# Linear attention and routed experts: exponential table after the last value copy, earlier queries, twelve wide tiles

## The diff under test

It does six things.
1. ACT loads the exponential table after its last copy of values, not between the copies. The square roots of the third chunk come before the copy of batch 3.
2. The values of batches 11, 13 and 15 are copied by DVE (`V_BY_DVE`). `choose` runs in two pieces instead of three; the exponential for alpha comes after that of the first keys.
3. The last two key projections (batches 14 and 15) stand ahead of `tokens`, which comes after batch 9. The queries of batches 0 and 1 are projected before the last four `keys_values`, and their features stand ahead of the last two `mask_kv`. `owners` moves into expert step 1 and the first load of the step words into step 10 of the attention loop.
4. In the loop `project_q(j+1)` stands behind `num(j-1)`, `out_project` ahead of `second`, and the denominators are ACT's.
5. `EARLY` is 20, so that twelve tiles are wide; 27 tiles are gathered before the first scatter, instead of 26, and POOL scales 20 instead of 24.
6. In the first chunk's `moments` the first wait is not filled with the next statistics; `FILLED` is 8.

```diff
-    FILLED = 9
+    FILLED = 8
...
-    CHOOSE = (0, 16, 28, 32)
+    CHOOSE = (0, 16, 32)
+    V_BY_DVE = (11, 13, 15)
+    WORDS_AT = 10
...
-    TOKENS_AT = 10
+    TOKENS_AT = 9
+    VALUES_FIRST = 12
...
-    EARLY = 24
+    EARLY = 20
+    UNSCATTERED = 27
...
-        v_done, v_copied = sem("v_done"), sem("v_copied")
+        v_done, v_copied, v_by_dve = sem("v_done"), sem("v_copied"), sem("v_by_dve")
...
+        def values_up_to(eng, b):
+            by_dve = [n <= b for n in V_BY_DVE].count(True)
+            wait_for(eng, v_copied, b + 1 - by_dve)
+            wait_for(eng, v_by_dve, by_dve)
+        def values_of(eng, b):
+            by_dve = [n <= b for n in V_BY_DVE].count(True)
+            if b in V_BY_DVE:
+                eng.wait_ge(v_by_dve, by_dve)
+            else:
+                eng.wait_ge(v_copied, b + 1 - by_dve)
...
         def hidden_bank(s):
...
         def q_bank(b):
...
-            return bank[1 if b % 2 else 3]
+            return bank[1 if b % 2 else (3 if b else 0)]
...
         def num_bank(b):
...
-            for t in range(EARLY + SCALE_LAG):
+            for t in range(UNSCATTERED):
...
-                if t >= SCALE_LAG:
+                if SCALE_LAG <= t < EARLY + SCALE_LAG:
...
-                if EARLY + SCALE_LAG + t < NT:
-                    gather(EARLY + SCALE_LAG + t)
+                if UNSCATTERED + t < NT:
+                    gather(UNSCATTERED + t)
...
-                if gr == 2:
-                    sqrt_of(2)
-                    sqrt_of_second()
-                    a.activation(warm[:, :], mean[:, 0:1], ACT.Exp, scale=0.0)
...
-                    copy_v((gr - LAG) * TG // TB + j)
-            act.wait_ge(max_ready, len(CHOOSE) - 1)
-            a.activation(alpha_e[:, :], aff_max[:, :], ACT.Exp, scale=-1.0).then_inc(sig_exp, 1)
+                    b = (gr - LAG) * TG // TB + j
+                    if b not in V_BY_DVE:
+                        copy_v(b)
+                    if b == 2:
+                        sqrt_of(2)
+                        sqrt_of_second()
+            a.activation(warm[:, :], mean[:, 0:1], ACT.Exp, scale=0.0)
...
             def exp_of_k(b):
...
-            for b in range(NB):
+            exp_of_k(0)
+            act.wait_ge(max_ready, len(CHOOSE) - 1)
+            a.activation(alpha_e[:, :], aff_max[:, :], ACT.Exp, scale=-1.0).then_inc(sig_exp, 1)
+            for b in range(1, NB):
...
+            def denominators(b):
+                act.wait_ge(num_done, b + 1)
+                wait_for(act, rden_ready, b)
+                nd = num_bank(b)[:, 0:TB * KVW].rearrange("p (j c) -> p j c", j=TB)
+                a.activation(den[:, :, :], nd[:, :, D:KVW], ACT.Copy, bias=EPS_ATT).then_inc(den_ready, 1)
...
             def copy_headsT(b, par):
...
-            steps.word(0)
-            for j in range(FFN_AT + NSTEP):
+            exp_of_q(0, 0)
+            exp_of_q(1, 1)
+            for j in range(1, FFN_AT + NSTEP):
...
-                if j < NB:
-                    exp_of_q(j, j % 2)
...
+                if j - 1 < NB:
+                    denominators(j - 1)
+                if j + 1 < NB:
+                    exp_of_q(j + 1, (j + 1) % 2)
+                if j == WORDS_AT:
+                    steps.word(0)
...
             def values(b):
...
-                wait_for(pe, v_copied, b - V_BANKS + 1)
+                if b >= V_BANKS:
+                    values_of(pe, b - V_BANKS)
...
-                if b == K_EARLY:
-                    pe.wait_ge(v_copied, NB - 1)
+                if K_EARLY <= b < K_BANKS:
+                    values_of(pe, NB - 2 if b == 2 else NB - 3)
...
             def keys_values(b):
...
+                if b == 0:
+                    values_up_to(pe, NB - 1)
...
             def project_q(b):
+                if b <= 2:
+                    pe.wait_ge(k_exp_ready, (NB - K_BANKS + 1, NB - K_BANKS + 2, NB)[b])
...
             def num(b, par):
...
-                pe.wait_ge(kv_ready, NB)
...
+                    pe.wait_ge(kv_ready, KV_PER_BANK)
...
+                else:
+                    pe.wait_ge(kv_ready, NB)
...
-            for b in range(NB - 1):
-                if K_EARLY + K_BANKS <= b + K_BANKS < NB:
+            for b in range(TOKENS_AT + 1):
+                if b >= K_EARLY:
...
-                if b == TOKENS_AT:
-                    tokens()
-            pe.wait_ge(k_exp_ready, NB)
+            for b in range(TOKENS_AT + 1 + K_BANKS, NB):
+                project_k(b)
+            tokens()
+            for b in range(TOKENS_AT + 1, VALUES_FIRST):
+                keys_values(b)
...
-            keys_values(NB - 1)
+            project_q(1)
+            for b in range(VALUES_FIRST, NB):
+                keys_values(b)
...
+            pe.wait_ge(w2_in, 16)
...
-            steps.word(0)
-            pe.wait_ge(w2_in, 16)
...
-                if j < NB:
-                    project_q(j)
...
+                if j + 1 < NB:
+                    project_q(j + 1)
...
+                if 0 <= j - 3 < NB:
+                    out_project(j - 3, (j - 3) % 2)
+                if j == WORDS_AT:
+                    steps.word(0)
...
-                if 0 <= j - 3 < NB:
-                    out_project(j - 3, (j - 3) % 2)
...
-            def moments(c, filling):
+            def moments(c, filling, until_there):
...
-                step(v_.tensor_tensor(ms_a[:, 2, 0:n], st[:, :, 2], st[:, :, 5], ALU.add), filling)
+                step(v_.tensor_tensor(ms_a[:, 2, 0:n], st[:, :, 2], st[:, :, 5], ALU.add), until_there)
...
-            moments(0, seen)
+            moments(0, seen, nothing)
...
-            moments(1, seen)
+            moments(1, seen, seen)
...
-            moments(2, rows_1)
+            moments(2, rows_1, rows_1)
...
-                dve.wait_ge(v_copied, CHOOSE[c + 1] // TB)
+                values_up_to(dve, CHOOSE[c + 1] // TB - 1)
...
+            def copy_v(b):
+                dve.wait_ge(v_done, b + 1)
+                v_.tensor_copy(v_all[:, TB * b:TB * (b + 1), 0:E + D],
+                               v_bank(b)[:, 0:TB * (E + D)].rearrange("p (j d) -> p j d", j=TB)).then_inc(v_by_dve, 1)
...
+            copy_v(V_BY_DVE[0])
...
-            for c in range(1, len(CHOOSE) - 2):
+            for b in V_BY_DVE[1:]:
+                copy_v(b)
+            for c in range(1, len(CHOOSE) - 1):
...
-            choose(len(CHOOSE) - 2)
...
+            mask_kv(2)
...
-            mask_kv(2)
...
-            owners()
...
-            mask_kv(4)
-            mask_kv(5)
...
             def scale(t):
...
-            def divide(b, par, between):
+            def divide(b, par):
...
-                v_.tensor_scalar(den[:, :, :], nd[:, :, D:KVW], EPS_ATT, None, ALU.add).then_inc(den_ready, 1)
-                between()
...
+                wait_for(dve, heads_ready, b)
...
-            def nothing_between():
-                pass
-            def attention(j):
-                q = (lambda: features_q(j, j % 2)) if j < NB else nothing_between
-                if 0 <= j - 1 < NB:
-                    divide(j - 1, (j - 1) % 2, q)
-                else:
-                    q()
+            features_q(0, 0)
+            features_q(1, 1)
+            mask_kv(4)
+            mask_kv(5)
...
-            dve.wait_ge(own_ready, 2)
+            dve.wait_ge(expert_ready, 1)
...
-            steps.word(0)
-            for j in range(FFN_AT + NSTEP + 2):
+            for j in range(1, FFN_AT + NSTEP + 2):
...
-                attention(j)
+                if j - 1 < NB:
+                    divide(j - 1, (j - 1) % 2)
+                if j + 1 < NB:
+                    features_q(j + 1, (j + 1) % 2)
...
+                if j == WORDS_AT:
+                    steps.word(0)
+                if s == 1:
+                    owners()
+                    dve.wait_ge(own_ready, 2)
...```

Three places of the new order matter for what follows. On ACT, from the square roots of the third chunk (`std`) on; of the kernel before first (its five copies of `xnT` and 14 of values that follow the table):
```order
L434 ACTIVATE std<-var,eps_ln 128x12
L439 ACTIVATE std<-var 128x32
L477 ACT_TABLE_LOAD
L477 ACTIVATE warm<-mean 128x1
L453 ACTIVATE v_all<-bank 128x2x136 x2
L443 ACTIVATE xnT<-bank 128x512
```

## The program it belongs to

```python
xn  = (x - mean) / sqrt(var + 1e-5)
q, k = elu(xn @ Wq.T) + 1, elu(xn @ Wk.T) + 1;  v = xn @ Wv.T      # 16 heads of 8
kv, k_sum = sum over tokens of k v^T, of k                         # per batch and head
att = (q kv / (q k_sum + 1e-6)) @ Wo.T
aff = xn @ centroids.T;  e = argmax(aff);  alpha = sigmoid(aff[e])
h   = relu(layernorm(xn, g[e], b[e]) @ w1[e].T + b1[e])
ffn = alpha * (xn + h @ w2[e].T + b2[e]) + (1 - alpha) * xn
out = x + att + ffn
```

## Where the time went without the edit

| what | value |
|---|---|
| median of 3 runs | 161.09 us |
| profiled execution: time, span | 161.04 us, 159.3 us |
| TensorE granted clock, mean | 0.988 |
| busy: PE, DVE, ACT, POOL | 142.7, 111.3, 100.3, 120.4 us |
| attention loop, first to last numerator on PE | 47.67 to 73.08 us |
| expert loop on PE, first to last | 73.84 to 152.1 us |
| DMA: bytes moved | 28.83 MB, mean 181 GB/s |

### Its profile

How to read it: one execution, slowest core, us unless ns; L and a number is a source line. 1 busy time by engine, 2 the same in 40 slices (tenths; PEclk the granted TensorE clock), 3 DMA queues, 4 the chain that set the end, 5 groups by cost and what they waited for, 6 DMA issues and landing times.

```text
span 159.3 us, 4683 instructions
## 1 busy us (share of the span) xinstructions
PE 142.7 (90%) x1138; PEld 134.4 (84%) x1138; DVE 111.3 (70%) x399; ACT 100.3 (63%) x321; POOL 120.4 (76%) x141
## 2 busy tenths in 40 slices
PE   3977699799979999999999999999999999999810
PEld 3966599698967888899899999999999999999710
DVE  3899986999977888899356655655677755655420
ACT  7434897999355667665666666666667666555500
POOL 7755420799778888888886857878878888888774
PEclk9999999999999999999999999999999999999995
DMA  4999100599918987668739997779788988633211
GB/s 147 320 330 418 45 4 0 189 345 280 266 32 253 312 250 209 188 169 210 178 100 235 263 313 197 190 176 212 193 189 173 178 177 173 105 37 37 49 49 49
DMA packets 26986, 28.83 MB, mean 181 GB/s; under 512 B 3025, under 2 KB 20945, under 8 KB 26833
## 3 DMA queue, kind: packets, MB, share of 16 engines
q1 hardware_dynamic: 21808, 23.69, 48.1%
q0 software_dynamic: 4864, 4.79, 20.1%
q10 hardware_dynamic: 288, 0.07, 0.2%
HBM read 17.92 MB, written 10.62 MB: 179 GB/s over the span
## 4 chain that ended last, share of the span: by engine, by line
PE 78%; DVE 9%; POOL 3%; ACT 3%; DMA 3%; issue 2%; DVEq 1%; SPq 1%
PE bank L678 23%; PE bank L666 22%; PE bank L615 6%; PE bank L631 5%; PE bank L648 4%; PE bank L621 4%; PE bank L639 3%; POOL out L398 3%; DVE stats L725 3%; PE bank L574 3%; PE bank L562 3%; DMA x<-in_x 3%; PE bank L658 2%; DVE xn L773 2%; PE bank L605 1%
## 5 line engine op out<-in xcount | busy, mean ns | idle before, releaser
L513 ACT ACTIVATE hT<-bank,b 128x128 f32<-128x128 f32 x156 | 44.5, 368 | 26.5 <-PE bank L666 26.3
L390 POOL DMA_INDIRECT out<-rows,token_at x24 | 37.9, 1580 | 8.0 <-DVE rows L1000 4.4
L678 PE MATMUL bank<-w,hT 128*128 x312 | 42.8, 280 | 0.7 <-ACT hT L513 0.7
L666 PE MATMUL bank<-zT,feat_k 128*128 128x128 f32 x312 | 41.2, 275 | 0.0
L678 PEld LDWEIGHTS bank<-w,hT 128*128 128x128 f32 x312 | 37.8, 191 | 2.2 <-issue 1.5
L666 PEld LDWEIGHTS bank<-zT,feat_k 128*128 128x128 f32 x312 | 37.9, 192 | 0.0
L377 POOL DMA_INDIRECT rows<-z_rows,token_at x24 | 24.2, 1010 | 4.4 <-issue 4.4
L406 POOL TENSOR_TENSOR feat_k<-feat_k,k_exp 128x256 f32<-128x256 f32 x16 | 14.4, 920 | 9.8 <-ACT k_exp L492 9.2
L985 DVE TENSOR_SCALAR zT<-xn,ln_g,ln_b 128x128 f32 x39 | 14.3, 367 | 8.9 <-issue 8.1
L1000 DVE SCALAR_TENSOR_TENSOR rows<-y_own,weight,rows 128x128 f32 x39 | 13.9, 357 | 8.3 <-DVE y_own L992 6.7
L385 POOL TENSOR_SCALAR scaled<-rows 128x128 f32<-128x128 f32 x24 | 15.0, 627 | 2.4 <-DMA rows<-z_rows,token_at 1.6
(11 more groups left out here) (122 smaller groups left out, 255.9 us busy)
## 6 DMA issues: line engine op xcount, KB each, us to landing
feat_k<-in_w1T SPq DMA_DIRECT2D x39, 256.0 KB, 4.0
z_rows<-xn SPq DMA_DIRECT2D x4, 528.0 KB, 4.9
z_base_rows<-xn SPq DMA_DIRECT2D x8, 264.0 KB, 5.3
x<-in_x SPq DMA_DIRECT2D x8, 256.0 KB, 4.6
w<-in_w2T SPq DMA_DIRECT2D x1, 2048.0 KB, 10.3
out<-x SPq DMA_DIRECT2D x8, 256.0 KB
z_base_rows<-x SPq DMA_DIRECT2D x16, 128.0 KB
b<-in_b SPq DMA_DIRECT2D x1, 512.0 KB, 5.1
```

What stands on the lines that cost most here:

```text
L390: g.indirect_dma_start(out=out_rows, out_offset=bass.IndirectOffsetOnAxis(ap=token_at[:, t:t + 1], axis=0), in_=rows[:, t, 0:D], in_offset ...
L513: last = a.activation(hT[:, par, c * P:(c + 1) * P], bank[hidden_bank(s)][:, c * P:(c + 1) * P], ACT.Relu, bias=b1[:, c, bass.ds(e, 1)])
L666: last = t_.matmul(bank[hidden_bank(s)][:, c * P:(c + 1) * P], w1_now[:, s % W1_RING * FC + c, :], zT[:, s % ZT_RING, :], start=True, stop ...
L678: last = t_.matmul(bank[y_bank(s)][:, 0:D], hT[:, par, c * P:(c + 1) * P], w2[:, bass.ds(e * (FC * D) + c * D, D)], start=(c == 0), stop=( ...
```

## Expected

POOL's queue was taken to bound the kernel: first scatter at 92.7, plus 59.2 of scatters and gathers, plus 1.84, gives a 153.8 us span against 159.3, 5.5 less, hence 155.5 us; range 154.6 to 156.4.

## On the chip

The edit saved 3.2% of the run time.

The changed kernel takes **155.97 us** (median of four runs, 155.43 to 156.46) against 161.08 of the kernel before beside it (four runs): a ratio of 0.9677, 95% interval 0.9649 to 0.9705. That is 5.1 us less. The profiled execution took 155.57 us with a span of 153.9.

What follows compares the result with a forecast made beforehand.

Steps and rivals of the forecast that it cites:

- POOL's chain: POOL's scatters and the gathers between them: 63.0 us before, 59.2 after, so 3.8 us less behind the first scatter.
- The gate: POOL's wait for stores to `zb_out` before the first wide gather: opens at 82.6 after a 4.5 us pause.
- the 0.9 us for `out_project` ahead of `second`: End of attention: the last add 0.9 us earlier because `out_project` no longer stands behind eight matmuls of `second`.
- Head: Start of the kernel up to the first keys: first keys out 1.6 us earlier, routing on DVE 1.1 earlier.
- Keys: Key sums, `tokens` and masks before the attention loop: numerator of batch 1 at 45.3 instead of 49.04, 3.7 us earlier.
- Loop: Attention loop on PE: net gain 0.4 us, between 0 and 0.8, making PE 4.1 us earlier.
- The drain: Rival: ACT stands another 1.38 us behind the table load, delaying everything behind the first keys; 156.9 us, chance 0.05.
- the slower loop: Rival: denominators crossing PE, ACT and DVE make each loop step one chain of 2.0 to 2.1 us; 161.4, chance 0.05.
- the half-lost head: Rival: DVE's queue of masks and features leaves PE only 2 us earlier, gate 2.1 later; 157.6 us, chance 0.15.
- PE's chain ends last: Rival: with an earlier store landing or shorter POOL loads, PE's `y_ready` sets the last scatter; 153.7 us, chance 0.2.

Runs made afterwards that it cites:

- out_behind_second: The changed kernel with `out_project` put back behind `second`, as before the change: 156.67 us, ratio 0.9729.
- add_ahead: The changed kernel with `add_attention` at the head of DVE's row in expert steps from 1 on: 154.49 us, ratio 0.9628.
- table_between: The changed kernel with the exponential table load put back between the value copies: 158.85 us, ratio 0.9839.
- after: The profiled execution of the changed kernel with no further edit: 155.57 us, span 153.9.
- den_on_dve: The changed kernel with the denominators back on DVE, directly ahead of the reciprocal: 157.26 us, ratio 0.9768.
- all_early21: The changed kernel with `EARLY` 21, the add first in expert steps, `mask_kv(0)` ahead of `hot_lanes(2)`, `slot_tokens` ahead of `words`: 153.26 us, ratio 0.9543.

## Review

### Why the prediction was right, point by point

**POOL's chain.** This is what carried it. From first to last scatter 59.2 us were foreseen and 59.16 measured, and the tail of 1.84 was 1.88. The first scatter, foreseen at 92.7, came at 92.86. The last `accumulate` was foreseen at 149.1 and came at 148.92. Two experiments bear the split out: with 24 narrow tiles the part behind the first scatter is again 63.0 us, and alone on the kernel before the wide tiles bring 1.3 us, since the gate opens late there.

**The gate.** Foreseen to open at 82.6, and it did at 82.65, but by errors that cancel; that is luck. The add ended 0.56 late (76.86 for 76.3). The term that failed is the 0.9 us for `out_project` ahead of `second`: from numerator 15 to the end of the last add it took 8.25 us before and 7.77 after, so 0.5, and `out_behind_second` gives back only 0.3. The step overlooked that DVE has an `accumulate` and a `turned` ahead of the add; `add_ahead` takes 0.7 out by moving them. The second store of the pair was then issued 0.97 behind the add as foreseen, and landed in at most 4.8 us where 5.3 was taken. The pause was 2.86, not 4.5, because POOL came 1.7 late (79.79 for 78.1): its first gather 0.5, and 1.29 in three waits for gathered tiles to land. None of that reached the time, since in this execution the gate and not POOL's arrival decides.

**Head.** First key sum foreseen 26.9, measured 26.50. The copies on DVE take 0.43 to 0.44 each, 0.42 was taken. For the first keys the sum had PE's stall as a gain (1.1 of its 1.5) and the load as a cost (1.4), and `table_between` agrees that the two leave no gain: `k_neg` at 25.45 there, with a head that was 0.5 late by itself, and at 25.47 in after. What the sum had too small is DVE's routing: `chosen` ends at 26.52 where it was 28.22, 1.7 us earlier and not 1.1, and that is where the table's place counts. The table stands in front of the first keys as said (24.07 to 25.35, then `warm`, then `k_neg` at 25.47). The rival by the Trainium skill, "ScalarE: Activation LUTs", section "What ACT_TABLE_LOAD costs", had 1.38 us of drain behind the load's 1283 ns. The load agrees (1.28); no drain shows, the next activation starts 1.29 after the load began.

**Keys.** POOL's 15 sums take 13.98 us with one wait of 0.24, foreseen without a pause to 41.9; they end at 41.45. Numerator 1, foreseen 45.3, came at 45.80, and the working of it failed in two places. I had it wait for DVE's masks (foreseen to end at 45.1, ended at 45.51). In fact PE's row from `tokens` on is full to it, and between the last sum of keys and numerator 1 that row holds numerator 0 and a third query, 0.92 us, which the sum left out: by PE's row it would have been 45.4. The other 0.4 are `tokens`: I let it follow from PE's sums and so from POOL, at 38.45; it came at 38.82, and what held PE was the bank that `mask_kv(0)` empties behind `hot_lanes(2)` on DVE (36.62 to 37.21, then the matmul at 37.36). DVE's routing row thus sets the tokens, and through it the table's place tells on everything behind.

**Loop.** PE is 4.0 us earlier at numerator 15, foreseen 4.1, but this too is luck. From numerator 1 to 15 it took 24.04 us before and 23.29 after: the loop gained 0.75, not 0.4, and makes up for the 0.5 that numerator 1 came late. The step of 1.68 is not PE's back-to-back work, as I had it: it was DVE's full row. With the denominators on ACT the step is 1.59 (50.63, 52.22, 53.80), with them back on DVE it returns to 1.67. So there was a gain of 0.09 a step beside the pauses; the word load took more of it back than the 0.2 to 0.5 foreseen: the step with it lasts 2.29 us, 0.70 more than its neighbours.

**The rivals.** The drain, the slower loop and the half-lost head did not come. "PE's chain ends last", at 153.7 us with a store that takes 3.5, did not come in the change's profile, but it is what the profile of `add_ahead` shows: landing within 3.3 us, the last scatter waiting for DVE, and 153.78 us; two more of its six executions are within 0.13 us of that.

**Left open.** Why the same last store lands within 3.3 us in one execution and after 4.8 in another, and how far the spread of times comes from this (each kernel has one profile, and in that of `all_early21` gathered tiles were late and not the store). Some 0.4 us of `den_on_dve`. The new order of projections and masks in part 3 and the `moments` of part 6 were not taken back by themselves, so what each brings is read from the timelines alone.

### What to carry to other kernels

Where an engine waits at a gate, time the two arrivals apart: work moved ahead of the gate is free while the pause lasts and costs in full after it, so a good split is found from the pause's length. Here eleven wide tiles were the best of those run; with the other edits in place, twelve were not run. A releaser named by the trace is one of the semaphores waited for; if the named work ended long before, look for the bank or buffer that must be emptied, and move that one. Two parts of a change can be worth little alone and much together, so a part is to be judged by taking it back as well as by making it alone.
